# Four query blocks ahead of the next rows' transposes, in a two-phase transformer kernel

### What is the reference?

```python
x = x + attn_a(layernorm(x))   # holographic mixing: cumulative sums of v * rotor
x = x + layernorm(x) @ sign(weight).T
x = x + attn_b(layernorm(x))   # causal attention, 16 heads of 64
x = x + layernorm(x) @ sign(weight).T

# attn_a: k = exp(1j * 10 * (x @ Wk)); v = x @ Wv
#   out = gate0 * Re(cumsum(v * rot) * conj(rot)) / sqrt(t)
#       + gate1 * Re(cumsum(v * conj(k_prev)) * k) / sqrt(t);  out @ Wo
# attn_b: softmax(Q @ K.T / 8, causal) @ V, then @ Wo.T + bo
# shapes: x (8, 2048, 1024), weights (1024, 1024), float32
```

### Which lines change?

On SyncE's queue the next rows are asked for ahead of the copy and the load of weights. On TensorE four query blocks instead of two stand ahead, not behind, the first two transposes of the next rows, and two blocks more ahead of the other two. VectorE empties the last two value blocks in step 6, behind that step's scans, not in step 7. ScalarE's evictions follow, laid between the statistics.

```diff
@@ SyncE @@
-                if k == 1:
-                    keep_w(3)
-                load_w(5 * k - 1)
                 if j < 2:
                     for t in range(4):
                         s.wait_ge(v_ap[2], j * 4 + t + 1)
                         s.wait_ge(d_x2[t], j * 16 + 16)
                         load_x(j + 2, t)
+                if k == 1:
+                    keep_w(3)
+                load_w(5 * k - 1)
@@ TensorE @@
                     if s == 6:
+                        for b in range(4 if k > 0 else 0):
+                            qk("q", j, b)
                         if k < NCH - 1:
                             turn_pair(0, k + 1, 0)
-                        if k > 0:
-                            qk("q", j, 0)
-                            qk("q", j, 1)
                     elif s == 7:
-                        if k > 0:
-                            qk("q", j, 2)
-                            qk("q", j, 3)
-                        if k < NCH - 1:
-                            turn_pair(0, k + 1, 2)
                         if k > 0:
                             qk("q", j, 4)
                             qk("q", j, 5)
                         if k < NCH - 1:
+                            turn_pair(0, k + 1, 2)
                             kr(k + 1, 0)
                             vp(k + 1, 0)
@@ VectorE, before sums(k, s) @@
-                        elif s in (6, 7):
-                            vv_out(j, 2 * s - 12)
-                            vv_out(j, 2 * s - 11)
+                        elif s == 6:
+                            vv_out(j, 0)
+                            vv_out(j, 1)
@@ VectorE, behind sums(k, s) @@
+                        elif s == 6:
+                            vv_out(j, 2)
+                            vv_out(j, 3)
@@ ScalarE @@
                     if s == 6:
                         if 0 < k < NCH - 1:
-                            for t in range(4):
-                                stat1(k + 1, t)
+                            stat1(k + 1, 0)
+                            stat1(k + 1, 1)
+                        if k > 0:
+                            qk_out(j, 0)
+                            qk_out(j, 1)
+                        if 0 < k < NCH - 1:
+                            stat1(k + 1, 2)
+                        if k > 0:
+                            qk_out(j, 2)
+                        if 0 < k < NCH - 1:
+                            stat1(k + 1, 3)
                         if k < NCH - 1:
                             turned1(k + 1, 0)
                             turned1(k + 1, 1)
                         if k > 0:
-                            qk_out(j, 0)
-                            qk_out(j, 1)
+                            qk_out(j, 3)
                     elif s == 7:
                         if k > 0:
-                            qk_out(j, 2)
-                            qk_out(j, 3)
+                            qk_out(j, 4)
+                            qk_out(j, 5)
                         if k < NCH - 1:
                             turned1(k + 1, 2)
                             turned1(k + 1, 3)
-                        if k > 0:
-                            qk_out(j, 4)
-                            qk_out(j, 5)
```

### Where does the old version spend its time?

The page is one execution under the profiler, slowest core; times in us unless marked ns, Lnnn a source line. Parts: engine busy times, 40 slices in busy tenths (PEclk is TensorE's granted clock), DMA queues, the critical chain, the costliest instruction groups (busy, mean ns, idle before and its releaser), DMA issues.

```text
span 967.1 us, 14598 instructions; the slowest of 8 cores (961.3 to 967.1 us)
## 1 busy us (share of the span) xinstructions
PE 806.1 (83%) x4128; PEld 344.4 (36%) x4128; DVE 618.6 (64%) x986; ACT 600.8 (62%) x841; POOL 197.7 (20%) x345
## 2 busy tenths in 40 slices
PE   1755687759998799987978789988889999999976
PEld 1311333324443344433424334433333333333333
DVE  5698969967798767988418854466334532563255
ACT  3788357565475644753245566676888888888810
POOL 2002111212011220111014311153033122430010
PEclk9978798988999989999989999999999999999989
DMA  8849607788582759617789214320121012100102
GB/s 214 216 81 206 102 1 150 253 240 153 149 237 99 235 150 184 209 74 202 239 234 306 72 44 153 110 104 6 55 93 56 12 44 88 44 2 23 64 2 87
DMA packets 43005, 120.80 MB, mean 125 GB/s; under 512 B 3504, under 2 KB 22960, under 8 KB 39728
## 3 DMA queue, kind: packets, MB, share of 16 engines
q1 hardware_dynamic: 32528, 105.19, 34.0%
q0 software_dynamic: 10400, 14.68, 10.9%
HBM read 97.32 MB, written 39.32 MB: 141 GB/s over the span
## 4 chain that ended last, share of the span: by engine, by line
PE 53%; DVE 17%; issue 12%; ACT 9%; DMA 5%; POOL 2%; DVEq 1%; SPq 0%; ACTq 0%; POOLq 0%
PE PTR L649 12%; PE PJB L876 10%; PE PKV L642 6%; PE PJA L642 4%; PE PJA L649 4%; PE PKV L853 3%; ACT XNS L1466 3%; PE PJB L649 3%; PE PTR L642 3%; DVE R L991 3%; PE PJB L642 3%; PE PJA L853 3%; DMA X<-x 3%; DMA q_s<-R 2%; DVE X L1168 2%
## 5 line engine op out<-in xcount | busy, mean ns | idle before, releaser
L1466 ACT ACTIVATE XNS<-PKV 128x1024 bf16<-128x1024 f32 x128 | 131.3, 1026 | 55.1 <-PE PKV L853 54.9
L876 PE MATMUL PJB<-XNS,R 128*128 128x512 bf16 (+3 forms) x640 | 144.3, 348 | 17.5 <-DVE X L1168 17.4
L642 PE MATMUL PKV<-R 128*128 128x512 bf16 x512 | 127.6, 405 | 12.6 <-DVE R L969 5.7
L605 POOL TENSOR_SCALAR_AFFINE_SELECT XNS<-XNS 128x256 bf16<-128x256 bf16 x128 | 54.3, 430 | 284.2 <-ACT XNS L1466 221.2
L1466 ACT ACTIVATE XNS<-PJA 128x1024 bf16<-128x1024 f32 x96 | 98.4, 1025 | 0.1
L649 PE MATMUL PTR<-RING,XNS 128*128 128x512 bf16 x384 | 95.2, 383 | 3.8 <-DVE XNS L1200 2.2
L876 PEld LDWEIGHTS PJB<-XNS,R 128*128 128x128 bf16 x640 | 59.8, 98 | 85.8 <-issue 30.1
L657 PE MATMUL PTR<-IDENTB,LNB 128*128 128x128 bf16 x512 | 44.4, 237 | 46.3 <-DVE LNB L1054 25.8
L642 PEld LDWEIGHTS PKV<-R 128*128 128x128 bf16 x512 | 52.1, 103 | 83.6 <-issue 32.1
L853 PE MATMUL PJA<-R 64*128 64x512 bf16 (+2 forms) x320 | 55.1, 337 | 14.5 <-ACT XNS L1466 12.6
L649 PE MATMUL PJA<-RING,XNS 128*128 128x512 bf16 x192 | 49.8, 419 | 20.1 <-DVE X L1072 13.3
(11 more groups left out here) (131 smaller groups left out, 1376.4 us busy)
## 6 DMA issues: line engine op xcount, KB each, us to landing
X<-x SPq DMA_DIRECT2D x16, 512.0 KB, 10.4
RING<-wsg_s SPq DMA_DIRECT2D x4, 2048.0 KB, 13.2
x_s<-X SPq DMA_DIRECT2D x12, 512.0 KB, 3.1
RING<-woa_s SPq DMA_DIRECT2D x3, 2048.0 KB, 14.8
RING<-wvb_s SPq DMA_DIRECT2D x3, 2048.0 KB, 12.5
RING<-wq_s SPq DMA_DIRECT2D x3, 2048.0 KB, 11.3
RING<-wkb_s SPq DMA_DIRECT2D x3, 2048.0 KB, 8.9
RING<-x_s SPq DMA_DIRECT2D x12, 512.0 KB, 3.3
```

The costliest lines, as they stand in the source:

```text
L605: g.affine_select(pb, pb, [[0, 2], [1, 128]], ALU.is_ge, 0.0, base=0, channel_multiplier=-1).then_inc(p_sel, 1)
L642: ins = t_.matmul(out, w[:, i * 1024 + c0:i * 1024 + c0 + 128], src[:, i * 512:i * 512 + 512], start=(i == 0), stop=(i == 7))
L876: ins = t_.matmul(PO2[h][:, q0:512], VS[kt // 4][:, va + h * 64:va + h * 64 + 128], pb[:, h * 512:h * 512 + nq], start=(i == 0), stop=(i = ...
L1466: s_.activation(pb, ps[:], AF.Exp, scale=0.125).then_inc(a_exp, 1)
```

### What were the times without the change?

| | before |
|---|---|
| time, median of 3 | 968.01 us (967.78 to 975.81) |
| profiled execution: time / span | 968.65 us / 967.1 us |
| TensorE matmul busy | 806.1 us (83%) |
| VectorE busy | 618.6 us (64%) |
| ScalarE busy | 600.8 us (62%) |
| span of the cores | 961.3 to 967.1 us |
| mean granted TensorE clock | 0.944 to 0.952 |

### What happened to the run time?

New time over old: 1.0139, so slower.

The changed kernel took 981.28 us (median of 4 runs, 978.92 to 984.64) against 968.47 us before: a ratio of 1.0139, 95% interval 1.0112 to 1.0165, so 1.4% slower.

What follows compares the result with a forecast made beforehand. TensorE was taken to idle in steps 6 and 7 of the first phase, waiting for normalized rows and value banks. Gains of 5.5, 4 and 1 us, 10.5 in all, gave 957.5 us, range 952 to 966.

Steps and rivals of the forecast that it cites:

- What bounds the kernel there: Steps 6 and 7, first phase: TensorE idles 7.99 us for normalized rows, 2.15 us for value banks at k = 1.
- the sum: First phase: gains of 5.5 us at k = 1, 4 at k = 2 and 1 at k = 3, 10.5 in all.
- its strongest rival: Emptying last value banks: VectorE stalls on staging stores in every chunk, about 971 us; no chance of its own given.
- The stores' 11.8 us: Value staging: landing time of its stores in the trace before; they now queue behind the later weight load.
- The pass to the end: After each place TensorE is the limit, or the chain starts from it, so the 10.5 us gain should reach the end.

### Why was the prediction wrong?

**The main cause.** The changed kernel is slower because VectorE stalls, in program order, on staging that an earlier store has not left yet: 14.3 us at k = 1 and 3.6 us at k = 2 on core 7. The change empties value blocks 2 and 3 a step sooner, 7.6 us after the store of block 0 was issued. In the same stroke it asks for the last of 4 MB of weights 3.4 us ahead of that store instead of 12.9, so that the first two stores land after 20.9 us and not 11.4. With these two stores put ahead of the weights, all else as changed, they landed after 2.8 us, the stall was gone, and the ratio fell from 1.0139 to 1.0025. With staging of their own for value blocks 2 and 3, and the stores left late, it fell to 1.0034.

**What bounds the kernel there** was read rightly: TensorE idles in steps 6 and 7 for the normalized rows and the value banks, and the rows came late. After the change the rows' statistics do start at once, at 202.72 us on core 7 and not at 207.04.

**The step that failed** is the sum: 5.5 us gained at k = 1, 4 at k = 2 and 1 at k = 3. It put the wait for the staging of the value blocks at nothing, although the prediction named that wait, in the right place and with the right mechanism, as its strongest rival. That rival was priced at 971 us with no working, an outcome within 1%, and only a chance of 0.04 was left for more than 1% slower. What the runs showed in place of the term is 6.5 to 14.6 us of stall at k = 1 and 1.0 to 4.9 at k = 2 on the eight cores; at k = 3, where the rival had it too, there was none. The next output projection then started 8.5 us later at k = 1 (median core), where a gain of 5.5 was forecast. The stores' 11.8 us came from the trace of before, although the prediction itself said that they would queue behind the later load; and it was not set against the time at hand: the staging is wanted 7.6 us after the issue, so even 11.8 us stall VectorE by about 4. With the weights asked for first as before, and all else as changed, the stall was indeed 4.0 to 5.7 us. So on the trace at hand a stall at k = 1 was to be expected, and only its length was open.

**A second wait was missed altogether.** Query block 4 reuses the staging of query block 0, and the change puts that eviction ahead of the second transposes' evictions on ScalarE. In the changed kernel the first stall hides it, since the queries are late anyway: on core 7 ScalarE does not wait for that staging at k = 1. With the value stores put ahead of the weights, and so the first stall gone, ScalarE waited 9.7 us there and TensorE 12.2 us, and the gain still did not come. With staging of their own for query blocks 4 to 7 as well, or with the transposes' evictions put first again, the kernel took 961.50 us (0.9916) and 960.89 us (0.9936).

**The gain itself** came near the forecast only with more staging than the changed kernel has. The table has the start in us of three pieces of work on TensorE, as the median of the eight cores of each profiled execution, from the timelines. The last two columns have the value stores first, and one thing more:

| start of | before | changed | value stores first | and query staging | and transposes first |
|---|---|---|---|---|---|
| output projection, k = 2 | 240.2 | 248.7 | 244.4 | 235.6 | 235.1 |
| output projection, k = 3 | 361.7 | 372.7 | 364.5 | 355.1 | 354.6 |
| attention | 493.4 | 502.6 | 493.6 | 483.6 | 486.5 |

With both waits gone by added query staging (fourth column of times) k = 1 gains 4.6 us where 5.5 were forecast, k = 2 a further 2.0 where 4 were, and k = 3 3.2 where 1 was: 9.8 in all, against 10.5. That the sum comes so near is luck, as its misses at k = 2 and k = 3 cancel; the time of the slowest core gained 5.8 us. With the staging as it was and the transposes' evictions first (fifth column) the gains are 5.1, 2.0 and a loss of 0.2: 6.9 in all. In the changed kernel the same differences are a loss of 8.5, a loss of 2.5 and a gain of 1.8.

**The pass to the end** held in the median: what had been lost or gained when attention began was kept to within about 1 us (median spans 963.8 before, 972.7 changed, 954.9 with both waits gone; attention 9.2 us later and 9.8 us earlier), and on single cores to within 4. That the time rose by 12.8 us and the median core of the profiled execution by 8.9 is the spread of the cores, as the slowest core counts. VectorE stood 6.5 to 14.6 us at k = 1 on different cores, whose stores landed after 13.7 to 22.2 us. The stall at k = 1 alone does not set a core's loss: core 3 stood 13.4 us and its span grew by 3.0, core 7 stood 14.3 and grew by 12.6.

What stays open: how the kernel with the weights asked for first compares, of which only one execution had all clocks high; and what makes the loss of single cores differ so much behind a like stall.

### What carries over to other kernels?

Whoever moves an eviction earlier has to take the distance from the store's issue to the next use of its buffer, and set it against the landing time behind what is now ahead in the queue (here 7.6 us against 20.9), not against the landing time in the old trace. When a large load is asked for later in a queue that works in order, list the small stores that come to stand close behind it and what waits for each of them. And where two reuses of staging lie one behind the other, the second does not show in a trace until the first is gone: put what the bottleneck needs next ahead of the eviction that may wait.

### What was not expected of the hardware?

A store of 384 KB landed after 2.5 to 4.9 us on the eight cores when it stood ahead of 4 MB of its queue, and after 13.7 to 22.2 us when it stood close behind them; the first four 128 KB query stores, behind the same weights and two more value stores, took 18.9 us in the median on core 7 with the first value stores put ahead. With the small stores ahead, the second 2 MB of the weights landed 17.0 us after their issue, against 20.9, on core 7; as they were issued 6.0 us later, they landed about 2 us later in all.
